# Another order for one unit of attention: maxima pieces, values and context turns by a fixed table

## The diff under test

The computed schedule gives way to a table for one unit. An entry is (slot of the unit, kind, units ahead of the running one, which piece or chunk). The values get a slot of their own for each of the twelve steps. Pieces are no longer filled in the order of their numbers, so that the first and the last of a unit are looked up.

```diff
-VALUES_SLOT = 1
-CTX_AT = [CB * G + 2, SLOTS + 2]
+VALUES_SLOT = (1, 3, 2, 1, 1, 0, 2, 1, 3, 0, 2, 3)
+EVAC_ITEM = (2, 2)
...
+PERIOD = (
+    (0, PIECE, 1, 5), (2, PIECE, 1, 4), (8, PIECE, 1, 9), (8, PIECE, 1, 7), (12, CTX, -1, 1), (14, NEG, 1, 0),
+    (15, PIECE, 1, 11), (16, PIECE, 1, 12), (19, PIECE, 1, 10), (19, PIECE, 1, 16), (20, PIECE, 1, 13),
+    (22, CTX, 0, 0), (24, PIECE, 1, 17), (25, PIECE, 1, 19), (26, PIECE, 2, 1), (29, PIECE, 1, 15),
+    (31, PIECE, 1, 18), (35, PIECE, 1, 14), (41, PIECE, 2, 3), (41, PIECE, 2, 6), (42, NEG, 1, 1), (45, PIECE, 2, 0),
+    (45, PIECE, 2, 2), (46, PIECE, 2, 8),
+)
...
     fills, place = {}, {}
...
+    most = max(ahead for _, _, ahead, _ in PERIOD)
+    for u in range(-most, UNITS + 2):
+        for slot, kind, ahead, which in PERIOD:
+            if 0 <= u + ahead < UNITS:
+                place[kind, u + ahead, which] = len(place)
+                fills.setdefault(min(max(-1, SLOTS * u + slot), SLOTS * UNITS), []).append((kind, u + ahead, which))
...
+def in_turn(pieces, v):
+    return sorted(pieces, key=lambda m: PLACE[PIECE, v, m])
+CHUNK_PIECES = (range(FIRST_CHUNK_PIECES), range(FIRST_CHUNK_PIECES, NP))
+FIRST_OF = {(v, in_turn(range(NP), v)[0]) for v in range(UNITS)}
+LAST_OF = {(v, c): in_turn(CHUNK_PIECES[c], v)[-1] for v in range(UNITS) for c in range(2)}
...
-                dve.wait_ge(S["emptied"], PLACE[PIECE, v, NP - 1 if c else FIRST_CHUNK_PIECES - 1] + 1)
+                dve.wait_ge(S["emptied"], PLACE[PIECE, v, LAST_OF[v, c]] + 1)
...
-                        if j == VALUES_SLOT:
+                        if j == VALUES_SLOT[(g - 2) % NQ]:
                             weigh_values(*divmod(g - 2, NQ))
                         fill_banks(G * (g - 2) + j)
```

More of the change, by code:

```diff
@@ L102 @@
 NP = len(PIECES)
-NEG0_AT = FIRST_CHUNK_PIECES + 3
-NEG1_AT = 3
-EARLY = 3 * G
 PIECE, NEG, CTX = "piece", "neg", "ctx"
+PERIOD = (
[5 more added lines that the diff above has]
+)
@@ L109, in vector_banks @@
 def vector_banks():
-    step = [(CH - KEYS[(q + 2) % NQ][2]) * G for q in range(NQ)]
-    time = [(step[n // G] + 200 * (FIRST_ITEM[n // G + 1] - FIRST_ITEM[n // G])) / G for n in range(SLOTS)]
-    cost = [150 + 2 * w * len(banks[0]) for banks, _, _, w, _ in PIECES]
     fills, place = {}, {}
[L119 to L148, removed]
@@ L149, in vector_banks @@
-    fill(SLOTS * UNITS, CTX, UNITS - 1, 1)
-    assert i == len(begins) and len(place) == UNITS * (NP + 4)
+    most = max(ahead for _, _, ahead, _ in PERIOD)
[4 more added lines that the diff above has]
+                fills.setdefault(min(max(-1, SLOTS * u + slot), SLOTS * UNITS), []).append((kind, u + ahead, which))
+    assert len(place) == UNITS * (NP + 4)
@@ L619, in _ @@
                     exp(u, n)
-                    if n == FIRST_ITEM[1] + 2 and u:
+                    if n == FIRST_ITEM[1] + EVAC_ITEM[1] and u:
                         evacuate_context(u - 1, 1)
-                    if n == FIRST_ITEM[CB + 1] + 2:
+                    if n == FIRST_ITEM[CB + 1] + EVAC_ITEM[0]:
                         evacuate_context(u, 0)
@@ L826, in _ @@
                         reduce_piece(u, which)
-                        if which in (FIRST_CHUNK_PIECES - 1, NP - 1):
-                            split_neg(u, int(which == NP - 1))
+                        for c in range(2):
+                            if which == LAST_OF[u, c]:
+                                split_neg(u, c)
                     elif kind == NEG:
@@ L998, in max_piece @@
                 k = v % BUFS
-                if m == 0:
+                if (v, m) in FIRST_OF:
                     pe.wait_ge(qk_loaded[k], 16 * UNIT_DMAS * (v // BUFS + 1))
```

## The computation

```python
h = _layernorm(x) * (1 + ca) + sa
q, k, v = rope(h @ wq + bq), rope(h @ wk + bk), h @ wv + bv      # 16 heads of 8
scores = einsum('bnqh,bnkh->bnqk', q, k) / sqrt(8)
scores = where(causal, scores, min)
ctx = einsum('bnqk,bnkh->bnqh', softmax(scores), v)
x = x + ga * (ctx @ wo + bo)
h = _layernorm(x) * (1 + cb) + sb
x = x + gb * moe(h)          # top 2 of 8 experts, 256 wide, silu(h1) * h3
```

## Baseline

| | before |
|---|---|
| median of 3 runs | 925.94 us (924.27 to 928.21) |
| the profiled execution | 924.12 us, span 922.2 us |
| busy over the span: TensorE matmul, VectorE, ScalarE, GpSimd | 793.0, 675.4, 553.3, 374.5 us |
| TensorE busy from 456 to 488 us (attention) | 28.06 of 32 us |
| VectorE, ScalarE busy in the same stretch | 24.69, 20.83 us |
| mean granted clock of TensorE | 0.95 |

### Its profile

The page is one execution under the profiler, slowest core; times in us unless marked ns, Lnnn a source line. Parts: engine busy times, 40 slices in busy tenths (PEclk is TensorE's granted clock), DMA queues, the critical chain, the costliest instruction groups (busy, mean ns, idle before and its releaser), DMA issues.

```text
span 922.2 us, 15179 instructions
## 1 busy us (share of the span) xinstructions
PE 793.0 (86%) x5440; PEld 465.6 (50%) x5440; DVE 675.4 (73%) x1020; ACT 553.3 (60%) x1063; POOL 374.5 (41%) x378
## 2 busy tenths in 40 slices
PE   5986889888988898889888988747999999999997
PEld 4543334333333333333333332645877877877875
DVE  5897588887877787778777860567777777777775
ACT  4931666676666666666766677544555555555553
POOL 6760122112211221122113224653766766667664
PEclk9985899999999999999999999957999999999998
DMA  6595411011101110111011000004232221221310
GB/s 210 177 297 171 150 38 26 13 38 39 36 3 38 38 36 4 38 38 37 3 38 38 1 2 2 1 1 120 58 68 60 77 68 52 80 70 48 80 35 11
DMA packets 33113, 53.98 MB, mean 59 GB/s; under 512 B 4768, under 2 KB 14496, under 8 KB 32544
## 3 DMA queue, kind: packets, MB, share of 16 engines
q1 hardware_dynamic: 31312, 50.48, 19.3%
q10 hardware_dynamic: 1744, 2.73, 0.8%
HBM read 37.34 MB, written 15.34 MB: 57 GB/s over the span
## 4 chain that ended last, share of the span: by engine, by line
PE 44%; POOL 20%; issue 13%; DVE 11%; ACT 10%; DMA 1%; POOLq 0%; DVEq 0%; ACTq 0%; SPq 0%
POOL gw_f L519 18%; PE ps L1044 15%; PE ps L1066 12%; PE ps L1008 9%; DVE neg L787 8%; ACT probs L607 6%; PE ps L1014 2%; PE ps L1029 2%; DMA x_sb<-in_x 1%; PE ps L971 1%; PE ps L972 1%; ACT k L573 1%; ACT xn L642 1%; ACT g_hi L683 1%; PE ps L965 1%
## 5 line engine op out<-in xcount | busy, mean ns | idle before, releaser
L787 DVE TENSOR_REDUCE neg<-ps 128x2 f32<-128x1024 f32 (+2 forms) x320 | 351.6, 1116 | 98.8 <-PE ps L1014 60.8
L607 ACT ACTIVATE probs<-ps 128x512 f32<-128x512 f32 (+2 forms) x640 | 320.5, 555 | 154.0 <-PE ps L1066 148.7
L453 POOL TENSOR_SCALAR_AFFINE_SELECT probs<-probs 128x512 f32<-128x512 f32 x128 | 81.6, 637 | 404.9 <-ACT probs L607 404.9
L519 POOL TENSOR_TENSOR gw_f<-g_f,wb 128x512 f32<-128x512 f32 x128 | 187.3, 1477 | 98.5 <-DVE g_f L898 98.4
L1066 PE MATMUL ps<-q,k 64*128 64x512 f32 (+3 forms) x768 | 150.5, 416 | 46.0 <-ACT probs L607 45.7
L1008 PE MATMUL ps<-k,q 64*128 64x512 f32 (+2 forms) x640 | 146.0, 453 | 28.9 <-DVE neg L787 28.1
L1044 PE MATMUL ps<-probs,v_unit 128*32 128x512 f32 (+3 forms) x1536 | 168.2, 511 | 0.4 <-POOL probs L453 0.2
L903 DVE TENSOR_TENSOR g_lo<-gw_f,g_hi 128x512 fp32r<-128x512 f32 x128 | 115.5, 903 | 53.8 <-ACT g_hi L683 53.6
L1066 PEld LDWEIGHTS ps<-q,k 64*128 64x128 f32 x768 | 68.8, 189 | 129.2 <-ACT probs L607 122.1
L683 ACT ACTIVATE g_hi<-gw_f 128x512 fp32r<-128x512 f32 x128 | 80.7, 632 | 73.9 <-POOL gw_f L519 67.0
L1008 PEld LDWEIGHTS ps<-k,q 64*128 64x128 f32 x640 | 63.1, 194 | 109.4 <-DVE neg L787 56.5
(11 more groups left out here) (115 smaller groups left out, 742.1 us busy)
## 6 DMA issues: line engine op xcount, KB each, us to landing
wb<-expert_w SPq DMA_DIRECT2D x64, 256.0 KB, 3.3
q<-q_split SPq DMA_DIRECT2D x64, 104.0 KB
k<-k_split SPq DMA_DIRECT2D x64, 96.0 KB
q_split<-qk_hi SPq DMA_DIRECT2D x16, 256.0 KB, 3.9
k_split<-qk_hi SPq DMA_DIRECT2D x16, 256.0 KB, 3.7
x_sb<-in_x SPq DMA_DIRECT2D x4, 512.0 KB, 4.3
q_split<-qk_lo SPq DMA_DIRECT2D x8, 256.0 KB, 4.0
k_split<-qk_lo SPq DMA_DIRECT2D x8, 256.0 KB, 3.8
```

The lines of the kernel that those rows point to most:

```text
L519: nc.gpsimd.tensor_tensor(gw_f[:, f % AHEAD, :], g_f[:, f % AHEAD, :], wb[:, f // 2, :], ALU.mult).then_inc(S["gw_done"], 1)
L607: nc.scalar.activation(probs[:, q % BUFS, heads[0]:heads[-1] + 1, off:], ps[:, at % SCORE_RING, 0:len(heads) * (CH - off)].rearrange("p (h ...
L787: nc.vector.tensor_reduce(dst, src, axis=X, op=ALU.max, negate=True).then_inc(S["emptied"], 1)
```

## Forecast, written ahead of the run

The prediction took TensorE's in-order queue in attention, with its waits for ScalarE and VectorE, to set the pace. It took 0.7 plus 0.2 us a unit, 0.9 us times 15.5 units, 14 us: 912 us, from 897 to 929.

## On the chip

Change in run time: -5.1%.

The changed kernel took 878.23 us in the median of four runs (878.0 to 879.06), the kernel before 925.11 us beside it: a ratio of 0.949, 95% interval 0.9465 to 0.9516. The profiled execution has a span of 876.2 us for 922.2 us. Work and instructions are the same; only the order differs.

A forecast was written before the change was run, and what follows sets the result against it.

The forecast's parts named there:

- the limit for a unit: TensorE's waits in attention, 2.5 us a unit for exponentials and 1.3 for reductions, are all an order can win.
- together 0.9 us: Forecast gain per attention unit: 0.7 us from waits for VectorE plus net 0.2 us from values behind the second pair.
- The second step: Scores in attention: the second pair comes sooner and may wait itself, like the 0.33 us seen; net gain 0.2 us a unit.
- The second context: Moved ten slots later, out of a unit's crowded start with two pieces and 1 us of values; no size of its own.
- The wait of 0.87 us ahead of a piece: TensorE's wait at the piece behind the turned maxima; should go, with a chunk's last pieces filled long before their maxima turn.
- VectorE's count: Work per slot: no three full pieces stand closer than VectorE empties them, save near slots 20 and 45.
- The way to the other side: Values no longer between six steps' pairs; if half of 96 second pairs wait, about 945 us; slower overall had chance 0.24.

The follow-up runs named there:

- the last two experiments: Kernel before with half of each exponential, 907.15 us; changed kernel with contexts and maxima turned in their old slots, 902.36 us.

## Afterwards

### Why the prediction was right in direction and wrong in size

The forecast was 912 us (897 to 929) for a measured 878.23 us. (A unit is four heads of one batch row, 16 in all; a piece is a part of the scores that TensorE fills ahead for VectorE to find the maxima in; the turns are the transposes of finished contexts and of maxima; the values are the matmuls that weigh v with the exponentials.) The direction was right: the order on TensorE sets the pace. So was the limit for a unit: of the 3.8 us that TensorE waited in it, 2.77 us were won. The main cause of the 47 us is that the new order puts other work into nearly every wait of TensorE: it stood for 37.8 us of 300 before and for 10.4 us after, with 26.5 to 26.8 us of work a unit in both, and a unit went from 30.28 to 27.51 us. Fifteen to sixteen units make 42 to 44 us of it; three stretches at a lower TensorE clock, which the trace before has and the one after has not, make 4.3 us.

- The step that failed is the share of the waits that would go, "together 0.9 us" a unit. It gave the waits of pieces for VectorE half (0.7 us) and those of scores for ScalarE, 2.5 us a unit and the larger ones, a net 0.2 us. Measured: from 1.35 us to no row left, and from 2.47 to 0.31 us. That is 3.5 us; a unit got 2.77 us shorter, and most of the difference is short idle time of TensorE for which no releaser is named, 7.0 us in 300 after and 0.4 us before.
- The second step behind that was to fear that a second pair of scores which comes sooner must wait. In the rows a pair of scores waits until two exponentials of 0.59 us are done, and pairs of 512 queries follow each other no closer than 1.16 to 1.19 us. So what counts is the work between two pairs, not whether it is the values. I judged each moved item by itself and never added up what would stand between each two pairs.
- The second context was taken to be in the way at a crowded start. With all four turns back in their old slots and the rest of the change kept, the kernel took 902.36 us and a unit 29.00 us: the turns pay where pairs of scores stand too close. There, 0.33, 0.45 and 0.68 us of waits for exponentials came back, 1.46 us of the about 1.5 us that the unit lost; at the start of the unit, with the second context in it again, no wait stands in the trace. How much of it is the second context's alone was not run.
- The wait of 0.87 us ahead of a piece, behind the turned maxima, went as forecast, but not surely for the reason given, that the last pieces of a chunk are filled long before. It also went with the new value slots alone and the pieces in their old places, where values stood ahead of the turned maxima and a wait of 0.45 us ahead of scores came instead. VectorE's count held: TensorE's idle time ahead of pieces is 1.5 us of 300. It holds through the mixed order: with the pieces in the order of their numbers in the same slots, pieces waited 0.61 us a unit and the kernel took 889.72 us.
- The way to the other side, values no longer covering the exponentials, did not happen. It did not even with the new value slots alone, with pieces and turns in their old places: scores waited 2.04 us a unit, for 2.47 before. Each part alone gives little: the new value slots alone gave 914.42 us, the new places of pieces and turns with values in their old slot 907.86 us, so 0.21 and 0.88 us a unit, for 2.77 us together. In these runs work moved away from one wait gained only where it landed in another.
- Another explanation, that the two kinds of waits are one chain begun by VectorE, falls: with reductions of half the length in the old order, pieces waited 0.33 us a unit but scores as long as ever (2.47 us), and a unit took 29.04 us. With exponentials of half the length, pieces waited as before (1.40 us). So neither kind came from the other.
- Why the clock fell in three units before is open. In the trace one fall stands behind waits of 0.88 and 0.33 us and about the time of one of 0.46 us, but eleven other units have like waits and no fall. The time lost is clear: in such a stretch (granted clock 0.56 to 0.59) values of 512 queries took 1.93 us for 1.06, and a unit 1.4 to 1.5 us more. The kernel after has no such stretch in attention, so that the change gave this back without my having counted it. The Trainium skill, "TensorE: Matmul & The Clock Gate", Part 1, says that the clock has two levels, 1.2 and 2.4 GHz, by how busy TensorE has been. The rows agree with the levels: the granted clock was 0.50 from 473 to 475 us of the trace before and 1.00 in most of attention. What made it fall they do not show.

### What to carry to other kernels

Where one in-order engine feeds two others through small rings, write down for each two successive fills of a ring how long the consumer needs (here two exponentials, 1.18 us) and what other work the engine has between them; place small independent work, turns and the narrowest values, in the gaps that are too short. Judge such a table whole: its parts alone may give little: here two of them gave less than a tenth and a third of what all gave together. The idle time that the trace names with its releaser was 3.8 us a unit here, and an order won 2.77 us of it. So a forecast should say which items will fill which waits before it takes a share.

### What the runs showed of the hardware that was not expected

The kernel before spreads over 923.5 to 930.1 us, and its runs order by the mean granted clock: 0.95 at 923.5 to 923.9 us, 0.942 to 0.945 at 927.6 to 930.1 us (seven runs beside the last two experiments). Gaps of less than 1 us in an else busy TensorE went with stretches of 4 us at a mean granted clock of about 0.57 in three of fourteen units; with halved exponentials, in six of fourteen units, each about 1.5 us longer.
